# First stage of a graph-network kernel: order of x's loads, degrees and output weights in parts among row tiles, another choice of split tiles, first tile in halves

### Which function is being tuned?

```python
def _message(X, A, W):
    deg = jnp.sum(A, axis=1, keepdims=True)
    A_norm = A / jnp.where(deg > 0, deg, 1.0)
    return A_norm @ X @ W

x = _layernorm(x + _message(x, adj, W_in) + _message(x, adj.T, W_out))   # layer 0
x = _layernorm(x + _L1_gnn_ref(..., x, adj, ...))   # relu((scaled adj @ x) @ W.T + b)
x = _layernorm(x + _L2_gnn_ref(x, adj, ...))        # two Chebyshev convolutions, two products each
x = _layernorm(x + _L3_gnn_ref(x, adj, ...))        # two masked attention layers
```

### What does the change do?

- The first tile of pair 0 is loaded in two halves of its columns, and TensorE waits for each by itself.
- x comes in four parts (row tiles 0-1, 2-7, 8-15, 16-31). Part 2 was issued after pair 3 and part 3 after pair 4; now part 2 is issued after pair 1 and part 3 after pair 3.
- Split pairs were those with i % 4 other than 0 (24 of 32); now they are those with i % 4 other than 3, without pair 0 (23). Pair 31, the last, is no longer split, low parts no longer lie in a high buffer, and the last pair whose high part lies in high buffer 2 is 29 instead of 31.
- Degrees of sweep 0 go in four parts behind pairs 17 to 20 (before: whole, behind pair 18), those of sweep 1 in two halves behind T = 1 and T = 2 (before: whole, behind T = 1). Output weights go in two halves behind pairs 22 and 23 (before: whole, behind 20), and behind T = 4 and T = 5 (before: whole, behind T = 3). VectorE's scaling moves back accordingly.
- ScalarE waits for its own reads of the last pair before T = 1.

```diff
--- before.py
+++ after.py
@@ -171,7 +171,7 @@
             return ring[:, n % FR, t * OC:(t + 1) * OC]
 
 
-        SPLIT = [i for i in range(2 * NO) if i % FR]
+        SPLIT = [i for i in range(1, 2 * NO) if i % FR != FR - 1]
 
         def is_split(i, t):
             return t == 1 and i in SPLIT
@@ -189,7 +189,7 @@
 
         X_SPLIT = {1: slice(0, 4 * OT), 3: slice(4 * OT, 8 * OT), 6: slice(8 * OT, NT)}
 
-        first_in = [sem("first_in0"), sem("first_in1")]
+        first_in = [sem(f"first_in{i}") for i in range(3)]
         loaded = [sem(f"loaded{i}") for i in range(FR)]
         tile_in = [sem(f"tile_in{i}") for i in range(RAW)]
         consts = sem("consts")
@@ -284,8 +284,11 @@
 
         def landed(eng, i, t):
 
-            if i == 0:
-                eng.wait_ge(first_in[t], 16)
+            if i == 0 and t == 0:
+                eng.wait_ge(first_in[0], 16)
+                eng.wait_ge(first_in[1], 16)
+            elif i == 0:
+                eng.wait_ge(first_in[2], 16)
             else:
                 eng.wait_ge(loaded[i % FR], 16 * (i // FR + (1 if i % FR else 0)))
 
@@ -349,14 +352,17 @@
                 sp.wait_ge(o_dve, i + 1)
                 src = adj[n * OT * P:(n + 1) * OT * P, sweep * OC:(sweep + 1) * OC]
                 if i == 0:
-                    for t in range(OT):
-                        sp.dma_start(pair_tile(i, t), src[t * P:(t + 1) * P, :]).then_inc(first_in[t], 16)
+                    half = OC // 2
+                    for h in range(2):
+                        sp.dma_start(pair_tile(i, 0)[:, h * half:(h + 1) * half], src[0:P, h * half:(h + 1) * half])\
+                          .then_inc(first_in[h], 16)
+                    sp.dma_start(pair_tile(i, 1), src[P:2 * P, :]).then_inc(first_in[2], 16)
                     load_x(1)
                 else:
                     sp.dma_start(ring[:, i % FR, :].rearrange("p (t c) -> p t c", t=OT),
                                  src.rearrange("(t p) c -> p t c", p=P)).then_inc(loaded[i % FR], 16)
-                if i in (3, 4):
-                    load_x(i - 1)
+                if i in (1, 3):
+                    load_x(2 if i == 1 else 3)
 
             for T in range(TILES):
                 c, g = divmod(T, NG)
@@ -408,7 +414,8 @@
                     out = [psum[:, 4 * sweep + c, :] for c in range(OC // CH)]
                     if sweep == 0 and u in [part.start for part in X_PARTS]:
                         pe.wait_ge(x0_in[[part.start for part in X_PARTS].index(u)], 16)
-                    landed(pe, i, t)
+                    if i > 0 or t > 0:
+                        landed(pe, i, t)
                     tile = pair_tile(i, t)
                     if is_split(i, t):
                         high, low = split_high_buf(i), split_low_buf(i)
@@ -425,23 +432,27 @@
                                                     start=False, stop=(u == NT - 1))
                     else:
                         for c in range(OC // CH):
+                            if i == 0 and t == 0 and c % 2 == 0:
+                                pe.wait_ge(first_in[c // 2], 16)
                             last = nc.tensor.matmul(out[c], x0[:, u, :], tile[:, c * CH:(c + 1) * CH],
                                                     start=(u == 0), stop=(u == NT - 1))
                 last.then_inc(o_pe, 1)
 
-            def degrees(sweep):
+            def degrees(sweep, part):
+
                 pe.wait_ge(ident_ready, 4)
                 pe.wait_ge(o_col, sweep + 1)
                 pe.wait_ge(o_copied, 4 * sweep + 1)
-                for t in range(NT // 2):
+                for t in range(TPC * part, TPC * (part + 1)):
                     last = nc.tensor.matmul(psum[:, 4 * sweep, t:t + 1], col_s[sweep][:, t * P:(t + 1) * P], ones[:, :],
                                             start=True, stop=True)
-                last.then_inc(o_mm, 1)
-
-            def out_rows(sweep):
+                if part == 3:
+                    last.then_inc(o_mm, 1)
+
+            def out_rows(sweep, banks):
                 pe.wait_ge(consts, 16 * N_CONSTS)
                 pe.wait_ge(o_scale, sweep + 1)
-                for bank in range(4):
+                for bank in banks:
                     pe.wait_ge(o_copied, 4 * sweep + bank + 1)
                     for t in range(TPC):
                         cut = slice((bank * TPC + t) * P, (bank * TPC + t + 1) * P)
@@ -451,10 +462,10 @@
 
             for i in range(2 * NO):
                 messages(i)
-                if i == NO + 2:
-                    degrees(0)
-                if i == NO + 4:
-                    out_rows(0)
+                if NO < i <= NO + 4:
+                    degrees(0, i - NO - 1)
+                if i in (NO + 6, NO + 7):
+                    out_rows(0, (0, 1) if i == NO + 6 else (2, 3))
 
             def multiply(T):
                 c, g = divmod(T, NG)
@@ -524,10 +535,11 @@
             for T in range(TILES):
                 c, g = divmod(T, NG)
                 multiply(T)
-                if T == 1:
-                    degrees(1)
-                if T == 3:
-                    out_rows(1)
+                if T in (1, 2):
+                    degrees(1, 2 * T - 2)
+                    degrees(1, 2 * T - 1)
+                if T in (4, 5):
+                    out_rows(1, (0, 1) if T == 4 else (2, 3))
                 if c >= 1 and g == (1 if kind_of(c - 1) in ELU_KINDS else 0):
                     rows(c - 1)
                 if c >= 1 and g == 6 and kind_of(c - 1) in XT_KINDS and kind_of(c - 1) != "cheb2f":
@@ -704,9 +716,9 @@
                 if i in X_SPLIT:
                     split_x(i)
                 column_sums(i)
-                if i == NO + 3:
+                if i == NO + 5:
                     scales(0)
-                if i == NO + 5:
+                if i == NO + 8:
                     residuals(0, slice(0, 4))
 
             def row_scales():
@@ -876,13 +888,13 @@
                 before = kind_of(c - 1) if c >= 1 else None
                 for g in range(NG):
                     low(NG * c + g)
-                    if c == 0 and g == 2:
+                    if c == 0 and g == 3:
                         scales(1)
-                    if c == 0 and g == 4:
+                    if c == 0 and g == 5:
                         residuals(1, slice(0, 2))
-                    if c == 0 and g == 5:
+                    if c == 0 and g == 6:
                         residuals(1, slice(2, 4))
-                    if c == 0 and g == 6:
+                    if c == 0 and g == 7:
                         row_scales()
                     if before is None:
                         continue
@@ -1118,6 +1130,7 @@
 
                     act.wait_ge(o_pe, FR + 2 * NO)
                     act.wait_ge(o_dve, FR + 2 * NO)
+                    act.wait_ge(o_act, OT * (FR + 2 * NO))
                 nc.scalar.activation(flat(high_tile(T)), raw_tile(T), ACT.Copy).then_inc(high_made, 1)
 
             def aggregate(c):
```

### What does the profiler show before the change?

The page is one execution under the profiler, slowest core; times in us unless marked ns, Lnnn a source line. Parts: engine busy times, 40 slices in busy tenths (PEclk is TensorE's granted clock), DMA queues, the critical chain, the costliest instruction groups (busy, mean ns, idle before and its releaser), DMA issues. The chain is left out here.

```text
span 2426.9 us, 33634 instructions
## 1 busy us (share of the span) xinstructions
PE 2345.4 (97%) x12800; PEld 1961.6 (81%) x12800; DVE 2101.4 (87%) x2720; ACT 1597.0 (66%) x1975; POOL 329.6 (14%) x331
## 2 busy tenths in 40 slices
PE   7999999999999999999999979999999799999997
PEld 3565788777788888888888859999999689999996
DVE  6988899999988888888888988888888689999995
ACT  5655567666777766677767656666666566666664
POOL 1000010244300000000023320111111211111111
PEclk9999999999999999999999989999999899999999
DMA  9877799999999989899999754444444355555540
GB/s 360 331 272 297 278 351 358 341 362 342 359 389 376 381 329 342 330 376 379 375 343 341 292 200 143 148 147 144 146 144 145 89 173 153 151 148 149 151 136 14
DMA packets 109551, 623.75 MB, mean 257 GB/s; under 512 B 12240, under 2 KB 14544, under 8 KB 52048
## 3 DMA queue, kind: packets, MB, share of 16 engines
q1 hardware_dynamic: 104752, 608.22, 70.0%
q0 software_dynamic: 4640, 13.38, 1.6%
HBM read 613.16 MB, written 8.39 MB: 256 GB/s over the span
## 5 line engine op out<-in xcount | busy, mean ns | idle before, releaser
L642 DVE TENSOR_TENSOR low_ring<-raw_ring,high_ring 128x2048 fp32r<-128x2048 f32 x384 | 874.1, 2288 | 126.2 <-ACT high_ring L1121 121.2
L1121 ACT ACTIVATE high_ring<-raw_ring 128x2048 fp32r<-128x2048 f32 x384 | 735.5, 1916 | 267.0 <-PE psum L481 256.0
L479 PE MATMUL psum<-high_ring,xs 128*128 128x512 f32 x1536 | 609.7, 397 | 21.3 <-DVE low_ring L642 21.3
L481 PE MATMUL psum<-high_ring,xs 128*128 128x512 f32 x1536 | 600.1, 391 | 0.0
L480 PE MATMUL psum<-low_ring,xs 128*128 128x512 f32 x1536 | 600.1, 391 | 0.0
L1236 ACT ACTIVATE pt_h<-psum 128x512 fp32r<-128x512 f32 x512 | 295.3, 597 | 285.8 <-PE psum L576 274.8
L946 DVE TENSOR_TENSOR pt_l<-psum,pt_h 128x512 fp32r<-128x512 f32 x512 | 341.1, 686 | 111.0 <-ACT pt_h L1236 104.5
L564 PE MATMUL psum<-pt_h,xs 128*128 128x256 f32 x2048 | 422.8, 290 | 2.3 <-DVE pt_l L946 2.2
L479 PEld LDWEIGHTS psum<-high_ring,xs 128*128 128x128 f32 x1536 | 289.4, 188 | 91.1 <-DVE low_ring L642 24.7
L564 PEld LDWEIGHTS psum<-pt_h,xs 128*128 128x128 f32 x2048 | 335.2, 190 | 12.3 <-DVE pt_l L946 7.6
L481 PEld LDWEIGHTS psum<-high_ring,xs 128*128 128x128 f32 x1536 | 289.3, 188 | 61.5
(11 more groups left out here) (157 smaller groups left out, 2041.5 us busy)
## 6 DMA issues: line engine op xcount, KB each, us to landing
raw_ring<-in_adj_t_dram SPq DMA_DIRECT2D x384, 1024.0 KB, 5.0
ring<-in_adj_dram SPq DMA_DIRECT2D x256, 512.0 KB, 3.8
ring<-in_adj_dram SPq DMA_DIRECT2D x31, 2048.0 KB, 8.2
x_d<-tmp_r POOLq DMA_DIRECT2D x16, 256.0 KB, 5.9
ring<-in_adj_dram SPq DMA_DIRECT2D x2, 1024.0 KB, 6.9
xr<-x_d POOLq DMA_DIRECT2D x8, 256.0 KB, 6.3
h_d<-hy POOLq DMA_DIRECT2D x16, 128.0 KB, 2.3
x_s<-x_d POOLq DMA_DIRECT2D x16, 128.0 KB, 4.6
```

The costliest lines, as they stand in the source:

```text
L479: nc.tensor.matmul(o, x_high, high[:, j, :], start=(u == 0), stop=False)
L481: last = nc.tensor.matmul(o, x_low, high[:, j, :], start=False, stop=(u == NT - 1))
L642: nc.vector.tensor_tensor(flat(low_tile(T)), raw_tile(T), flat(high_tile(T)).bitcast(fp32), ALU.subtract).then_inc(low_made, 1)
L1121: nc.scalar.activation(flat(high_tile(T)), raw_tile(T), ACT.Copy).then_inc(high_made, 1)
```

### How fast was the old version?

| what | before |
|---|---|
| time, median of 3 (lowest to highest) | 2424.14 us (2423.68 to 2425.11) |
| time of the profiled execution | 2428.72 us, span 2426.9 us |
| TensorE busy, whole span | 2345.4 us (97%) |
| VectorE busy, whole span | 2101.4 us (87%) |
| TensorE busy, 0 to 20, 20 to 40, 40 to 60, 60 to 80 us | 12.77, 13.90, 19.40, 18.49 of 20 us |
| TensorE busy, 80 to 220 us | 20.00 of 20 us in each slice |
| TensorE busy, 220 to 240, 240 to 260, 260 to 280 us | 15.52, 20.00, 17.50 of 20 us |
| granted clock, 140 to 160 and 240 to 260 us | 0.83 and 0.82 of full speed |
| DMA share, 0 to 20, 20 to 40, 40 to 60, 60 to 80 us | 0.91, 0.90, 1.00, 0.85 |
| unsplit tile on TensorE: 8 matmuls (line 428) | 3.59 us |
| VectorE: column sum, low part of a tile (mean) | 2.29 us, 2.28 us |
| ScalarE: high part (line 1092), high tile (line 1121) | 1.90 us, 1.91 us |

### Faster or slower?

About level: a run takes 0.21% less time than it did.

| | before | after |
|---|---|---|
| median (lowest to highest), 15 executions each | 2424.14 us (2423.68 to 2428.12) | 2419.97 us (2417.03 to 2422.19) |
| ratio after to before, 95% interval | | 0.9979 (0.9972 to 0.9987) |
| profiled execution, and its span | 2428.72 us, 2426.9 us | 2422.1 us, 2420.3 us |

The change makes the kernel about 5 us faster (0.21% of 2424, by the ratio; the two medians lie 4.2 us apart), where 11 us were forecast. Both profiled executions are longer than the median of their kernel, by 4.6 us before and by 2.1 us after, so the difference of the two spans (6.6 us) says more than the change is worth.

A forecast was written before the change was run, and what follows sets the result against it. The prediction took TensorE to bound the kernel where the change acts. Its terms, 3.5 + 3 + 5.5 - 0.7, gave about 11 us gained: 2413 us, range 2406 to 2420.

The forecast's parts named there:

- Early x: Pairs 3 to 5: early loading removes the wait of 7 us or so, half returns at pairs 4 and 5; 3 to 4 us gained.
- Each microsecond of idle time taken from TensorE should reach the end: From 80 to 220 us and the passes behind: TensorE is busy throughout, so idle or half-speed time removed there reaches the end.
- Degrees of sweep 0: Behind these degrees: short parts among full tiles avoid the lower clock (next 8 matmuls 6.57 us instead of 3.59); 3 us gained.
- End of the stage: From pair 31 into the first pass: most of 4.48 us idle and slow matmuls behind go, T = 1 waits 1.5; 5 to 6 us.
- the 0.7 us for the pair that is no longer split: One pair fewer split: costs TensorE about 0.7 us and saves VectorE 2.28 us.
- The halved first tile: At the start: TensorE begins a microsecond earlier, most of which the wait for pair 1 takes back.

### Why was the prediction right in direction and twice too large?

The main cause of the measured 5 us: the last row pair is no longer split, so T = 0 no longer waits for it. The 4.48 us in which TensorE idled there are gone, 1.74 us ahead of T = 1 have come, and the new choice of split tiles alone took the kernel to a ratio of 0.9987 (0.9978 to 0.9996), about 3.2 us. The second cause is that the degrees in short parts no longer slow TensorE's clock: degrees and output weights in parts alone gave 0.9991 (0.9982 to 1.0), about 2.2 us, a gain that the traces show and the times alone barely do. Each of the two put back in the changed kernel cost less, 1.7 us and 1.0 us, with intervals that overlap the change's. The early loads of x show no gain beside them: with the loads put back in the changed kernel it took 2418.69 us, 0.9975 (0.9966 to 0.9984) of the kernel before, against 0.9979 for the whole change.

Point by point:

- **Early x, forecast 3 to 4 us, measured none in the time.** This is the step that failed. The forecast took away the wait at pair 3 (TensorE 4.96 us behind ScalarE's 9.06 us for x), let half of the gain return as a wait for the landings of pairs 4 and 5, and put nothing down for VectorE, on whose low parts TensorE waits. The wait does go, and TensorE starts pair 4 3.77 us sooner. But VectorE hardly gains: its own wait of 5.74 us for x is gone, and it waits 4.35 us for pair 4 instead, which lands at 40.6 us with part 3 of x ahead of it and at 39.5 us with x's loads put back. From there VectorE has no pause. The change splits pairs 4, 5 and 6 in a row, and VectorE owes each two column sums and a low part, 3 x 2.29 us, and between them 2.29 us for the low part of x. It starts the low part of pair 6 at 61.04 us, and with x's loads put back at 61.89: 0.85 us of the lead are left. The profile of the change loses these to the clock, which falls behind TensorE's wait of 2.52 us for that low part (4 matmuls in 2.07 us instead of 1.20), and pair 7 starts at 65.25 us, against 65.21 before. Four other runs bear this out. With x loaded late in the changed kernel pair 7 starts at 65.26 us, with the new split tiles alone at 65.33. With only the degrees and output weights put back whole, where the clock did not fall there, it starts at 64.64. With pair 5 not split either, which takes one low part from VectorE and adds work to TensorE, it starts at 62.12 us, 3.1 us sooner, of which 2.3 come from VectorE and 0.9 from the clock, and the kernel takes 2416.49 us, 0.9967 (0.9954 to 0.9979) of the kernel before.
- **"Each microsecond of idle time taken from TensorE should reach the end": too simple.** It held behind pair 7, where the profile has TensorE busy for 20.00 of 20 us, and not ahead of it, where from 40 to 60 us of the changed kernel VectorE is busy for 19.05 of 20 and TensorE for 17.82. The Trainium skill (Trainium Kernel Development and Optimization, Best Practices) says that matmul busy time is not the measure of how near TensorE is to its roofline. No run here measures that distance; the stretches show that from 80 to 140 us VectorE, at 19.4 to 19.7 of 20, had next to no slack beside a TensorE that read as full.
- **Early x and the new split tiles mend the same wait.** Pair 3 needs a cut of x only where it is split, and the change no longer splits it. The forecast counted the early load for that wait and did not see that the other part removes it by itself. With the old split tiles beside the early load (the changed kernel with only these put back), pair 7 starts at 63.08 us: 2.1 us of lead are left, which the new split tiles use up.
- **Degrees of sweep 0, forecast 3 us: right mechanism, sized from one execution.** In all three profiles with whole degrees (the kernel before and two of the runs) the granted clock from 140 to 160 us falls, to 0.83, 0.91 and 0.91; in all five with parts it is 1.00. But the matmuls behind them lose 2.98 us only in the profile of before (8 in 6.57 instead of 3.59); in the other two 24 matmuls take 12.24 and 12.03 us instead of 10.46, 1.8 and 1.6 us. All degrees and output weights in parts, in both sweeps, gave 2.2 us by the ratio. In the first pass the parts also have a price that the forecast put at nothing: up to T = 9 TensorE waits three times for VectorE's low parts behind T = 1 (0.60, 0.82 and 1.91 us), where with whole degrees it waits twice (0.58 and 1.91), 0.8 us more in each of the five traces with parts. The Trainium skill (TensorE: Matmul & The Clock Gate, The HAM clock gate) says that the number of slow matmuls at the start of one kernel differs from run to run. These three traces are of three kernels and of a later place; there 1.6 to 3.0 us were lost behind the same 32 matmuls.
- **End of the stage, forecast 5 to 6 us: right mechanism, too large.** T = 0 follows the last pair at once, as forecast, in all five kernels with the new split tiles; in the three with the old ones 4.47 to 4.48 us of idle time stay. T = 1 then waits 1.74 us (forecast 1.5) for high and low parts that need the last slot, so 2.7 us of idle time are saved. The new split tiles alone are worth 3.2 us, which already has the 0.7 us for the pair that is no longer split in it. The rest of the forecast was clock time behind T = 0 and the degrees of sweep 1, taken from a profile of before that was 4.6 us longer than its median. Behind the idle time the low clock cost T = 0 1.6 us there (4.92 us from its start to that of T = 1, against 3.30 without the wait), and 1.1 and 0.9 us in the other two kernels with the old split tiles. What a typical execution of before loses is not shown; none was profiled.
- **The halved first tile: about as forecast.** TensorE starts at 5.94 us instead of 7.23, and pair 1 at 16.13 instead of 16.45, since pair 1 lands at 16.0 us either way. It was not run by itself.

### What carries over to other kernels?

Where two engines are both near full, a wait removed from one can be lost at the next join of the two: follow the lead through the timeline of both, here to pair 7, before it is counted, and look for what the other engine then waits for. A stage end that waits for the last and heaviest piece of work is mended by making that piece the light one. Take a loss that comes from the clock from several executions, since one profile can hold nearly twice what others of the same work show.

### What did the runs show of the hardware?

- TensorE's clock falls behind 32 matmuls of one column each although the engine never idles in them: 32 in 3.62 us, and the granted clock of the stretch is 0.91. For 3 to 6 full matmuls behind them it is at the lower of its two levels, 1.2 GHz (0.85 us from one full matmul to the next instead of 0.43). Eight of them, 0.95 us, between full tiles leave it at 1.00.
- The same wait does not always cost the same. T = 8 waits about 1.9 us for VectorE in the changed kernel and in the one with degrees in parts alone. Behind it the clock of the stretch from 260 to 280 us was 0.91 in the first and 1.00 in the second. Likewise at pair 6: behind a wait of 2.52 us the clock fell in the changed kernel, and behind 2.55 us with x's loads put back it did not. Both levels also occur among the runs that keep the degrees of the change, so executions of one kernel may well differ by the 5 us that the change's 15 show (2417.03 to 2422.19). The mean granted clock of the shortest was 0.993, of the two longest 0.990; that the clock makes this spread is likely and was not tested by itself.
